# Neighbour sums: seven blocks of edges counted by products instead of eight

**Trace summary.** How to read it: one execution, slowest core, us unless ns; L and a number is a source line. 1 busy time by engine, 2 the same in 40 slices (tenths; PEclk the granted TensorE clock), 3 DMA queues, 4 the chain that set the end, 5 groups by cost and what they waited for, 6 DMA issues and landing times. The chain is left out here.

```text
span 5741.8 us, 72549 instructions
## 1 busy us (share of the span) xinstructions
PE 4025.8 (70%) x19686; PEld 2990.3 (52%) x19734; DVE 2757.6 (48%) x9599; ACT 1418.2 (25%) x3017; POOL 3126.5 (54%) x3181
## 2 busy tenths in 40 slices
PE   5888885744454554446777777676674899999798
PEld 2444454633333333345555555555532688888566
DVE  7655422333342333253333333333796776666682
ACT  3333430000000000012323333333451333333330
POOL 5777765566666666515555555555154456555121
PEclk9999997866776676757887888888787999999898
DMA  6444443433333333312222222222626877666101
GB/s 224 153 152 157 153 153 113 123 93 90 93 90 93 91 90 98 85 35 56 44 43 43 43 43 43 42 45 41 204 92 205 275 235 217 204 170 170 21 1 45
DMA packets 342901, 627.26 MB, mean 109 GB/s; under 512 B 73249, under 2 KB 179886, under 8 KB 336139
## 3 DMA queue, kind: packets, MB, share of 16 engines
q0 software_dynamic: 127808, 285.98, 19.4%
q1 hardware_dynamic: 214701, 336.61, 18.1%
HBM read 509.99 MB, written 112.35 MB: 108 GB/s over the span
## 5 line engine op out<-in xcount | busy, mean ns | idle before, releaser
L963 POOL DMA_INDIRECT e_ring<-table,erow x1040 | 996.2, 958 | 531.2 <-issue 258.9
L1272 PE MATMUL e_sums<-e_ring,e_onehot 128*128 128x257 f32 x2080 | 699.3, 497 | 694.5 <-issue 505.9
L2278 POOL DMA_INDIRECT t_source<-source_rows,t_index x816 | 772.8, 947 | 694.6 <-DVE t_parts L2361 435.1
L1272 PEld LDWEIGHTS e_sums<-e_ring,e_onehot 128*128 128x128 f32 x2080 | 503.3, 253 | 877.0 <-issue 594.3
L1372 POOL DMA_INDIRECT e_ring<-table,esrc x544 | 530.9, 976 | 438.2 <-PE e_sums L1462 326.9
L553 POOL DMA_INDIRECT r_ring<-rows,esrc x528 | 587.5, 1113 | 242.9 <-issue 122.6
L1451 PE MATMUL e_total<-e_loads,e_times 128*128 128x256 f32 x3712 | 599.0, 302 | 36.7 <-DMA e_loads<-table 20.2
L2439 PE MATMUL t_out<-t_w,t_hidden 128*128 128x256 f32 x1600 | 475.8, 430 | 142.4 <-issue 139.3
L1451 PEld LDWEIGHTS e_total<-e_loads,e_times 128*128 128x128 f32 x3712 | 501.0, 191 | 92.2 <-issue 33.4
L1168 DVE SCALAR_TENSOR_TENSOR big<-e_sums,within,big 128x257 f32 x130 | 63.0, 484 | 856.3 <-remote 730.3
L2429 PE MATMUL t_raw<-big,t_w 128*128 128x256 f32 x1600 | 444.5, 434 | 35.7 <-issue 33.0
(11 more groups left out here) (493 smaller groups left out, 6334.1 us busy)
## 6 DMA issues: line engine op xcount, KB each, us to landing
e_loads<-table SPq DMA_DIRECT2D x512, 256.0 KB
table<-r_stage SPq DMA_DIRECT2D x49, 1024.0 KB
t_near<-near_rows SPq DMA_DIRECT2D x102, 256.0 KB
outputs<-first_outputs SPq DMA_DIRECT2D x49, 512.0 KB
first_outputs<-t_stage SPq DMA_DIRECT2D x96, 256.0 KB
e_ring<-table,erow POOLq DMA_INDIRECT x1040
t_source<-source_rows,t_index POOLq DMA_INDIRECT x816
table<-n_split SPq DMA_DIRECT2D x49, 256.0 KB
```

The source lines that it names most:

```text
L963: eng.indirect_dma_start(ring[:, t % RING, 0:D], None, table, bass.IndirectOffsetOnAxis(ap=b.erow[:, EARLY + t:EARLY + t + 1], axis=0)).th ...
L1272: eng.matmul(sums[g % SUMS][:, 0:ACCW], onehot[t % ONEHOTS][:, :], ring[:, t % RING, :], start=(t % GROUP == 0), stop=(t % GROUP == GROUP ...
L2278: eng.indirect_dma_start(source[s][:, q, :], None, a.source_rows, bass.IndirectOffsetOnAxis(ap=index[s][:, q:q + 1], axis=0)).then_inc(gat ...
```

**Starting point.**

- time, median of 3 runs: 5741.17 us (5736.04 to 5743.64)
- profiled execution: its time, its span: 5743.7 us, 5741.8 us
- TensorE matmul, weight load busy: 4025.8 us (70%), 2990.3 us (52%)
- VectorE, ScalarE, GpSimd busy: 2757.6 us (48%), 1418.2 us (25%), 3126.5 us (54%)
- products of counts and loaded rows (L1451): 3712 records, 599.0 us busy
- gathers of the stage (L1372): 544, 530.9 us busy, 438.2 us idle before them
- products of gathered tiles (L1462): 1088 records, 310.4 us busy

**Computes.**

```python
src = randint(0, 6250, (200000,))
dst = (6250 * uniform(200000) ** 2.0).astype(int32)      # then both sorted by dst
...
h_self = feat @ W_self
h_neigh = feat @ W_neigh
h_sparse = _maxk(h_neigh, MAXK)                          # table2 in the kernel
msg = h_sparse[src]
summed = jax.ops.segment_sum(msg, dst, num_segments=n)
deg = jax.ops.segment_sum(jnp.ones((src.shape[0],)), dst, num_segments=n)
neigh = summed / jnp.maximum(deg, 1.0)[:, None]
return h_self + neigh
```

**Modification.** Seven blocks are counted by products, not eight. The eighth block, which had six windows, is taken off the list; its 128 tiles are gathered, so 672 tiles are gathered and not 544. All that follows from `DENSE` follows by itself: the groups (`GROUPS` 512 to 448), the tiles among which they are dealt out, and in `relation_sums` the widths of a few small operations that find each block's windows.

```diff
@@ -55,8 +55,8 @@
 HALFW = 25
 STEP = 12
 PARTS = 3
-DENSE = 8
-DWINDOWS = (1, 2, 2, 4, 4, 4, 6, 6)
+DENSE = 7
+DWINDOWS = (1, 2, 2, 4, 4, 4, 6)
 DSTEPS = (16, 8, 8, 8, 8, 8)
 DWIDE = max(DWINDOWS)
 LOGD = 14
```

**Forecast.** TensorE was taken to fill the neighbour sums from the four-window blocks on. From 5741 us, 133 us of products leave and 55 us of gathered tiles come (net -78), plus 8 us for GpSimd and traffic: 5671 us, range 5650 to 5695.

**After the run.** The edit cost 1.8% of the run time.

The change made the kernel slower: 5844.23 us (median of 8) against 5742.41 us (median of 8), ratio 1.0181, 95% interval 1.0162 to 1.0199. The prediction said 5671 us, faster.

What follows compares the result with a forecast made beforehand.

Steps and rivals of the forecast that it cites:

- What the eighth block costs by products (2.08 us a group, 133 us) against its 128 tiles by gathers (0.43 us each on TensorE, 55 us): TensorE in the neighbour sums: removing 64 six-window groups saves 133 us, 128 more gathered tiles cost 55 us, net -78 us.
- The sum: Whole kernel: 5741 us, less 78 us of TensorE work in the neighbour sums, plus 8 us, gives 5671 us.
- GpSimd comes level with TensorE, but a ring of 24 tiles evens it out; I add 4 us: Four-window blocks of the neighbour sums: gathers' floor 414 us against TensorE's 413 us, evened out by the ring; 4 us added.
- The added cost of traffic in the two-window blocks (4 us): Two-window blocks, DMA engines 0.88 busy: 23 more tiles each may cost beyond TensorE's 20 us; 4 us added.
- The other side that was named: Four-window blocks: gathers keep their own pace under traffic, so 672 take 1127 us, time 5871 us; slower given chance 0.04.

**Why the prediction was wrong.**

The prediction was 5671 us, a gain of 71 us; measured were 5844 us against 5742 us, a loss of 102 us, ratio 1.0181 (1.0162 to 1.0199).

**Main cause.** While GpSimd sends indirect gathers one straight after another, every 1.25 us, the updates of TensorE's semaphores come late. The 128 added gathers left it few pauses in which they could come. ScalarE and VectorE wait for these updates, TensorE has only two tables of counts before it must wait for ScalarE, and so TensorE stood idle for 208 us of the stage where it had stood for 79 us, and behind its holes ran for some time at the lower level of its clock. With each gather replaced by a plain load of as many rows and bytes from SyncE, and the work of TensorE, VectorE and ScalarE kept, the stage took 927.9 us and not 1097.1 us, the kernel 0.9909 of the time before, and the lag of the updates fell from about 3 us to 0.02 us at the 90th percentile. Of the 169 us, 141 are TensorE's idle time (208 against 67 us); the rest is that its products took longer, with the lower level of the clock granted for 116 us against 55 us.

**What the eighth block costs by products (2.08 us a group, 133 us) against its 128 tiles by gathers (0.43 us each on TensorE, 55 us): right, as far as the runs separate it.** With plain loads in the gathers' place the stage took 927.9 us against 995.7 us before, 68 us less, and with 128 of the 672 gathers left out 923.7 us, 72 us less. The sum had said 78 us less, and 70 us with 8 us added for GpSimd and for traffic. The measured 68 us are not the exchange of work alone, since the plain loads also freed the stage of the delays that the 544 gathers had caused before. The same piece of work has the same length there: from the first table product at 5099.68 to the gathered tiles' product at 5101.75 it is 2.07 us, and two tiles take 0.87 us, in the run with plain loads:

```profile
5099.68 0.81 PE L1434 MATMUL e_tally<-e_place,e_row 128*128 128x384 bf16 x4
5100.19 1.72 PE L1450 MATMUL e_total<-e_loads,e_times 128*128 128x256 f32 x12
5101.75 1.03 PE L1461 MATMUL e_sums<-e_ring,e_onehot 128*128 128x256 f32 x4
5102.62 0.81 PE L1434 MATMUL e_tally<-e_place,e_row 128*128 128x384 bf16 x4
```

**"GpSimd comes level with TensorE, but a ring of 24 tiles evens it out; I add 4 us": this is the step that failed.** The working had 414 us of gathers against 413 us of TensorE in the four-window blocks, which was already a warning: GpSimd has to send without a break to keep up. It was taken for a limit on GpSimd alone, that a ring of 24 slots covers. It was a limit on everybody, since GpSimd in that state delays the semaphore updates that the others wait for. The ring did its part, TensorE did not wait for gathered rows but at the start; the term was mis-sized at 4 us where it cost about 169 us (1097.1 less 927.9). The sign of it stood in the trace before. At the start of this very stage, where GpSimd sends its first 24 gathers without a wait, TensorE, VectorE and ScalarE stood still together for some 9 us, and ScalarE copied a table of counts 14.2 us after the end of its products. And in another stage with such strings, the relation sums, 1040 gathers took 996.2 us busy and 531.2 us idle, 1.47 us each and not 1.25 us, with gaps of three microseconds ahead of some that the profile puts down to "remote".

```profile
2002.36 0.94 POOL L963 DMA_INDIRECT e_ring<-table,erow  x1 [3.27 <-remote]
...
2016.58 0.94 POOL L963 DMA_INDIRECT e_ring<-table,erow  x1 [3.12 <-remote]
```

At even 1.47 us a gather, 672 gathers would have taken 988 us, and nearly all of the gain would have been gone.

**The added cost of traffic in the two-window blocks (4 us).** It was not measured by itself. Traffic is not what slowed the stage: gathers of a quarter of the bytes, with the DMA engines at 0.46, gave the ratio 1.0186 (1.0151 to 1.0222), that of the change.

**The other side that was named (the gathers' pace is their own, 1.68 us each, 5871 us, chance 0.04).** The time was near it: 672 gathers in 1097 us are 1.63 us each. The reason given, the traffic, was not the one, nor is it a pace that GpSimd keeps by itself: with 188 us more work on it the 672 gathers took 1.58 us each. It deserved a much higher chance, since nothing in the trace before had shown TensorE and a nearly saturated GpSimd together at full speed, and its start of the stage had shown the opposite.

**What the pauses do.** With a memset of 1.12 us on GpSimd after every fourth gather the stage became shorter, 1059.7 us, and the kernel's ratio 1.0098 (1.0060 to 1.0137); with one of 0.33 us after each gather it stayed at 1084.4 us, ratio 1.0162 (1.0103 to 1.0221). So adding work to the engine that seemed short of time helped, if it came as one pause long enough for updates to come: after the change most recorded ones came later than 1.5 us after the start of the last gather (4.5 per us, against 0.62 per us before that), and a short memset lets the next gather start after 1.46 us. It helped in part only; the kernel stayed slower than the one before.

The Trainium skill, Perfetto Trace Analysis, "Summary: the profiler window per engine type", says that a matmul's reported end is an estimate that leaves out the semaphore's propagation, and that a GpSimd-issued DMA's window is the generation of its descriptors and not the movement of data. This case agrees with both: the updates lagged the reported ends by about 3 us and more in one case of ten while the reported ends looked regular (with plain loads by 0.02 us), and a gather's window had the median 0.947 us with a quarter of the bytes and 0.949 us with all of them. The Trainium skill, TensorE: Matmul & The Clock Gate, "The cost: per-tile semaphore tail", says of small products packed into one array that their semaphore increments serialize, at 26.3 ns each, and that a single one behind the last saves time. No run here has packed products. Here a third fewer updates, with the ring's slots released four at a time, made the stage 27 us longer (1123.6 us).

**What stays open.** It is shown that sending gathers holds up TensorE's updates, that bytes and traffic do not matter, and that a pause over a microsecond long after four gathers helps where half a microsecond after each does not. By what path in the chip a gather's sending reaches TensorE's updates no run shows, nor what decides how much harm it does. The length of the unbroken strings was not settled: after the change TensorE is 0.95 busy in a string's fifth gather, 0.72 in the sixth and 0.52 in the eighth (of which there are only 8), but a string is long also because something else was late; and with 128 gathers left out 64% of the gathers still followed the last within 1.4 us, against 68% after the change, while the stage took 923.7 us. With the pause after every fourth gather the updates still lagged by 2.3 to 2.9 us in one case of ten.

**What to carry to other kernels.**

When work is moved from a busy TensorE to indirect gathers, look at how close GpSimd's new load comes to a gather without pause: short of it (544 gathers in 924 us, 1.70 us each) TensorE ran nearly freely, near it (672 gathers in the 928 us that TensorE needs would be 1.38 us each, and 1.25 us in the four-window blocks) everybody who waits for TensorE's semaphores paid. A ring buffer covers late data, not late semaphore updates; leaving GpSimd pauses of over a microsecond won back a part (1059.7 us of 1097.1 us). More buffers between TensorE and whoever answers to it may cover them as well; no run tried that. And when waits carry odd names, of transfers long done or "remote", take that as a sign of late updates and compare the semaphore's time with the product's end.

**What the runs showed of the hardware.**

- In the first 1.5 us after the start of a gather TensorE's recorded semaphore updates came at 0.62 per us, later at 4.5 per us (trace after the change). ScalarE's own updates in the same trace, of which 321 of 512 have a record, kept to 0.01 us of their recorded ends even at the 99th percentile. With no gathers, TensorE's kept to 0.02 us at the 99th percentile, and all 1632 have a record.
- 24 gathers sent at 1.25 us each, with no wait between them, held up an update of TensorE's: the products ended at 4357.07 us, and ScalarE, which waited for these and earlier products alone, went on at 4371.22 us (trace before).
- The harm is far from proportional: 0 gathers gave a stage of 927.9 us, 544 gave 923.7 us with the same other work, and 672 gave 1097.1 us.
- More work on GpSimd (168 memsets of 1.12 us) made the stage 37 us shorter.
- Behind a hole of 3.61 us TensorE's granted clock was at 1.2 GHz, and eight products took 2.27 us and not 1.29 us; the lower level was granted for 116 us of the stage after, 58 us before and 55 us with plain loads.
